# Expert numbers of the tail's routed tiles, loaded into TensorE registers in one batch

**Profile.** The page is one execution under the profiler, slowest core; times in us unless marked ns, Lnnn a source line. Parts: engine busy times, 40 slices in busy tenths (PEclk is TensorE's granted clock), DMA queues, the critical chain, the costliest instruction groups (busy, mean ns, idle before and its releaser), DMA issues.

```text
span 646.6 us, 18552 instructions
## 1 busy us (share of the span) xinstructions
PE 582.7 (90%) x6831; PEld 442.7 (68%) x6831; DVE 491.8 (76%) x1133; ACT 431.8 (67%) x745; POOL 202.7 (31%) x186
## 2 busy tenths in 40 slices
PE   3555899999999989999999999999999998878994
PEld 2444677777777757777777777777777776666653
DVE  6999577887687867768777879787778786665486
ACT  2576798677677765777677677776776676545472
POOL 4787000020020471001104774111047734306330
PEclk9789899999999998999999999999999998967598
DMA  9700667964543544344445555545445522123421
GB/s 256 273 1 2 196 192 247 280 213 144 220 160 132 173 154 173 147 157 149 165 160 174 199 177 174 175 149 164 161 170 201 178 72 58 56 70 96 122 64 49
DMA packets 64648, 98.62 MB, mean 153 GB/s; under 512 B 4121, under 2 KB 45873, under 8 KB 64561
## 3 DMA queue, kind: packets, MB, share of 16 engines
q1 hardware_dynamic: 58592, 87.83, 40.8%
q0 software_dynamic: 3584, 7.35, 3.8%
q10 hardware_dynamic: 2384, 2.26, 1.2%
HBM read 80.63 MB, written 16.78 MB: 151 GB/s over the span
## 4 chain that ended last, share of the span: by engine, by line
PE 68%; DVE 9%; issue 9%; DVEq 5%; POOL 4%; ACT 3%; DMA 1%; ACTq 0%
PE ps_o L789 8%; PE ps_o L793 8%; PE ps_o L791 7%; PE ps_s L728 7%; PE ps_s L733 7%; PE ps_s L732 7%; PE ps_s L731 7%; POOL xs_rows L523 3%; PE ps_y L838 2%; PE ps_y L833 2%; PE ps_z L821 2%; PE ps_y L839 1%; PE ps_t L804 1%; PE ps_y L840 1%; DVE base L1312 1%
## 5 line engine op out<-in xcount | busy, mean ns | idle before, releaser
L610 ACT ACTIVATE e_f<-ps_s 128x512 f32<-128x512 f32 x256 | 152.4, 597 | 104.3 <-PE ps_s L733 102.7
L1092 DVE TENSOR_TENSOR e_l<-e_f,e_h 128x1024 bf16<-128x1024 f32 x128 | 159.5, 1246 | 80.0 <-ACT e_h L612 76.0
L793 PE MATMUL ps_o<-xa,e_l 128*128 128x129 f16 x1024 | 182.6, 222 | 0.0
L789 PE MATMUL ps_o<-xa,e_h 128*128 128x129 f16 x1024 | 182.5, 223 | 0.0
L791 PE MATMUL ps_o<-xl,e_h 128*128 128x128 bf16 x1024 | 182.3, 221 | 0.0
L612 ACT ACTIVATE e_h<-e_f 128x1024 f16<-128x1024 f32 x128 | 135.3, 1057 | 4.0
L789 PEld LDWEIGHTS ps_o<-xa,e_h 128*128 128x128 f16 x1024 | 100.6, 98 | 8.3 <-issue 2.5
L791 PEld LDWEIGHTS ps_o<-xl,e_h 128*128 128x128 f16 x1024 | 101.1, 99 | 5.9
L728 PE MATMUL ps_s<-mask_i,noedge 128*128 128x128 bf16 x1024 | 100.0, 221 | 3.1 <-ACT kqh L586 2.4
L793 PEld LDWEIGHTS ps_o<-xa,e_l 128*128 128x128 bf16 x1024 | 100.6, 98 | 0.0
L523 POOL DMA_INDIRECT xs_rows<-w_in,idx x56 | 63.1, 1126 | 117.7 <-issue 117.7
(11 more groups left out here) (209 smaller groups left out, 1063.4 us busy)
## 6 DMA issues: line engine op xcount, KB each, us to landing
adj_in<-in_adj_dram SPq DMA_DIRECT2D x32, 2048.0 KB, 9.0
xs_rows<-xs SPq DMA_DIRECT2D x18, 256.0 KB, 8.9
xs<-xs_rows SPq DMA_DIRECT2D x18, 256.0 KB
ys_rows<-w_in SPq DMA_DIRECT2D x18, 256.0 KB, 2.4
base<-in_x_dram SPq DMA_DIRECT2D x4, 512.0 KB, 6.7
out_dram<-base SPq DMA_DIRECT2D x8, 256.0 KB, 2.6
w_in<-in_L_ffn_W_dram ACTq DMA_DIRECT2D x1, 1024.0 KB, 9.2
xs_rows<-w_in,idx POOLq DMA_INDIRECT x56
```

Of the source, the lines that this page charges most:

```text
L610: A.activation(e_f[:, n % 2, b * CH:(b + 1) * CH], ps_s[:, v % 3, :], ACT.Exp, scale=SC).then_inc(e_ok, 1)
L789: M.matmul(ps_o[:, s, 0:D + 1], e_h[:, u, w], tile(xa, j), start=False, stop=False, skip_group_check=True)
L793: mm = M.matmul(ps_o[:, s, 0:D + 1], e_l[:, u, w], tile(xa, j), start=False, stop=True, skip_group_check=True)
L1092: V.tensor_tensor(e_l[:, u], e_f[:, n % 2], e_h[:, u], ALU.subtract).then_inc(el_ok, 1)
```

**Timings so far.**

| | before |
|---|---|
| median of 3 runs | 648.16 us |
| the profiled execution | 648.33 us |
| its span | 646.6 us |
| TensorE matmul busy, share of the span | 582.7 us, 90% |
| granted clock of TensorE, 540 to 563 us | 0.93 |
| 563 to 584 us | 0.71 |
| 584 to 609 us | 0.64 |
| 609 to 646.6 us | 0.86 |

**Reference program.**

```python
Qn = _cos_normalize(features @ Wq.T)
Kn = _cos_normalize(features @ Wk.T)
raw_att = Kn @ Qn.T
att = jnp.where(adj > 0, raw_att, NEG) * TEMP
att = jax.nn.softmax(att, axis=1)
prop_fea = att @ features
...
gate_logits = x_flat @ Wg + bg + bias
topk_vals, topk_idx = jax.lax.top_k(gate_logits, TOP_K)
topk_w = jax.nn.softmax(topk_vals, axis=-1)
...
h = jax.nn.relu(jnp.einsum('td,edh->teh', x_flat, W1) + b1)
y = jnp.einsum('teh,ehd->ted', h, W2) + b2
out = jnp.einsum('ted,te->td', y, combine)
```

**Patch.** The loads of the 20 tail tiles stand together ahead of the tail's loop; before, the first stood ahead of its tile and each other one between the hidden product of the tile before and the projections of that step.

```diff
             pe.wait_ge(e_ok, PAIR * C * S)
+            for m in range(N_MAIN, M_T):
+                if m not in owners:
+                    load_owner(m)
             for n in range(C * S, STEPS):
                 for m in tiles(n):
-                    if n == C * S:
-                        load_owner(m)
                     pe.wait_ge(h_ok, m - 2)
                     hidden(m, z_of(m))
-                for m in tiles(n + 1):
-                    load_owner(m)
                 for m in projected(n):
                     project(m, owners[m])
                 for m in turned_at(n):
```

**Predicted.** The prediction took the tail to be bound by TensorE's issue order and the DVE evictions of every fourth step. A 10 us batch, less 2.5 hidden and 3.4 given back, made about 4 us longer: 652.3 us, range 647.3 to 658.0.

**Effect.** Change in run time: +0.87%.

The changed kernel takes 652.38 us in the median of 6 runs (652.06 to 655.0) against 647.63 us before (6 runs, 644.99 to 648.93): a ratio of 1.0087, 95% interval 1.0065 to 1.0109. It is slower by 4.75 us. The profiled execution took 652.13 us with a span of 650.4 us, 3.8 us above the span of before.

The account below looks back on a forecast made before the run.

Parts of the forecast that it names:

- The price of a load: Ahead of the first tail tile: one register load costs 0.5 us, in series, so the batch is about 10 us.
- the first gap: First tail tile's last weight product to next transpose: 0.83 us with one load, 0.61 of them idle for no shown reason.
- The idle time that hides the batch: Ahead of the tail's first projection: idle 0.68, 0.61, 0.74 us and the loads' share hide about 2.5 us.
- The five stalls of 2.2 us without a releaser: Ahead of tail projections: late starts that no engine ended, read as exposed loads; 2.2 us given back.
- The other steps: Tail steps without such stalls or eviction waits: about 0.1 us given back each, twelve steps making 1.2 us.
- Steps that wait for an eviction: Tail steps held by DVE evictions, every fourth step: moving the load out gains nothing.
- The rival, loads that overlap and vanish in the idle time: Ahead of the tail: loads cost 0.1 us each, batch of 2 us hidden, 3.4 us kept; chance of faster 0.15.

**Why the prediction was right.**

The main cause of the measured outcome is the serial price of the loads: 20 of them, put where TensorE has no other work, hold it for 12.22 us, 0.61 us each, and delay the first projection of the tail by 10.40 us; with the batch made twice the pause is 25.15 us. The shorter tail, from its first projection to the first product of the dense part, gives 4.63 us of it back.

The forecast was a batch of 10 us, less 2.5 us that it hides in idle time and 3.4 us that it gives back: about 4 us longer. Its direction came from the right mechanism, but all three terms were mis-sized. In the two profiles they are 12.22 - 1.82 - 4.63 = 5.77 us; the spans differ by only 3.80 us since the dense part was 1.69 us shorter and the tail began 0.28 us earlier, neither of which is shown to come from the change. That 652.3 us met the measured 652.38 us is luck: the errors cancelled.

- **The price of a load, said to be 0.5 us, in series.** In series was right; the size was 0.61 us in the changed kernel and 0.65 us for the second batch. It had been read from two gaps of the kernel before as 0.4 to 0.75 us, so the bounds held it; the idle 0.61 us of the first gap, with nothing taken off for the start of a product, is the measured price. The Trainium skill, page "DMA: Bandwidth & Descriptors", section "Latency and other measured facts", gives a `tensor_load` a floor of about 600 ns, without saying what is loaded or from where. The 0.61 us of this trace, for a load from SBUF into a register with its two register instructions, agrees.
- **The idle time that hides the batch, said to be 2.5 us of 10.** The first projection was to come 7.5 us later and came 10.40 us later. A batch of 12.22 us with 10.40 us of delay leaves 1.82 us hidden. The three idle times that were counted (0.68, 0.61 and 0.74 us, 2.03 us in all) did go; against them the products up to the first projection took 0.2 us longer, at the lower clock that they had behind the pause. The rest of the 2.5 us, a share of the loads beside these idle times, did not appear.
- **The five stalls of 2.2 us without a releaser, read as exposed loads.** Right: with the loads replaced by register copies, a kernel of 640.58 us, not one is left, and with the loads kept in place behind a batch the waits still have `PE ps_y L833 <- issue: 2.2, 4, 0.9`.
- **The other steps, said to give 0.1 us each, 3.4 us with the stalls.** This was too small: the tail gave 4.63 us, and 5.89 us with no loads and no batch. The 0.1 us was read from a gap of 0.25 us between a hidden product and a projection with a load in between, where products start 0.11 us apart. That gap was no price of the load: in the changed kernel it is 0.25 us too, with no load. The size holds at that clock all the same, where the load passes behind products that are still queued: such a step took 1.89 us with a load before the change and 1.82 us without after it. At the full clock, which the prediction gave no term, the step took 1.84 us with a load (in the kernel with the batch and the loads in place) and 1.33 us without (in the kernel with register copies). So with a load in each step TensorE is held at about 1.85 us at either level, by the load at 2.4 GHz and by the products at 1.2 GHz, and in these profiles the tail became shorter only where the loads were gone and the clock was higher at once. In the changed kernel the clock of the tail was 0.81 against 0.63, and TensorE's busy time there 5.72 us shorter.
- **Steps that wait for an eviction gain nothing.** Right in kind: the wait for VectorE's eviction grew from 3.6 to 7.2 us in all, so a part of the time freed ended there.
- **Not foreseen: the dense part, 1.69 us shorter in the two profiles.** It goes roughly with the clock of the execution (37.72 us at 0.86, 36.03 us at 0.99; with the loads kept behind the batch, 36.70 us at 0.97), and with the batch made twice it took 37.74 us at 0.91. So it isn't shown to be due to the change.
- **The rival, loads that overlap and vanish in the idle time (645.0 us),** fell with the batch made twice: 12.93 us more for 20 loads more.
- **A rest of TensorE that raises the clock,** a rival that came up with the result, is neither needed nor enough for the shorter tail. With register copies and no pause the tail took 35.06 us. With the pause put in and the loads left in place the kernel took 659.74 us and its tail 40.72 us, as long as before. And in the changed kernel the first products behind the pause start 0.11 us apart, at the lower level.

What stays open is why the clock of the tail was 0.81 to 0.90 in the three profiles without loads between the products and 0.63 and 0.75 in the two with them. The clock of one kernel differs from run to run (0.948 to 0.968 over the span for the kernel before), so five profiles don't settle whether the loads lower it, or whether the pause had a part in raising it. The size of the slowdown hangs on this: between runs whose clocks over the span are alike the changed kernel was 5.8 to 8.4 us slower (655.0 us at 0.954 against 649.25 us at 0.953; 653.73 us against 645.29 and 647.44 us, all at 0.96; 652.06 and 652.27 us against 644.47 us, all at 0.968), not 4.75 us as between the medians.

**What to carry to other kernels.**

A register load that an engine does itself is work of that engine, though the profile gives it no row: price it by a gap without a releaser that holds one load, no wait and no queued products, and multiply. Putting loads together saves nothing if they run one after the other. Here a load was cheap where TensorE had products queued ahead of it, and one load a step was 4.75 us faster than the batch in front; a placement in the eviction waits was not tried. And a price read at a low clock is not the price at a high one: what passes behind slow products stands bare behind fast ones.

**What the runs showed of the hardware.**

- A load of one integer from SBUF into a TensorE register, with the two register instructions behind it, took 0.61 us in a row of 20 and 0.63 us in a row of 40 (25.15 / 40), with no overlap between neighbours, even though all addresses were known from the start.
- With one such load in a step, the step took 1.84 us at the full clock and 1.89 us at the lower one; without it 1.33 us and 1.82 us.
- After 12.22 us without a product TensorE stood at its lower level: its first products started 0.11 us apart, the last ones ahead of the pause 0.06 us.
